# A new order of the work between the attention and the first groups of the state-space block

## The edit

TensorE now turns the normalised tiles among the products with `w_concat`: each turned tile is written into PSUM in the order time by batch, and after four tiles ScalarE and VectorE each take the four banks in four contiguous passes of 128x512 (`x_half`). The scale of each row is made per tile with Ln and Exp on ScalarE instead of a square root and a reciprocal. The value products of the first half use four PSUM banks, five of them run before the parameters are ready, and one convolution runs inside the parameters' wait on ScalarE. The low halves of the first half's values (`vl`) are made by POOL, in a multiply and a subtract, instead of by VectorE. The coefficients of unit 0 have a buffer of their own (`coef0`), so those of unit 1 are spread ahead of the groups; `early_h` and `early_l` lie elsewhere. The scaling of group 0's norms (`scaled`) comes after a quarter of unit 1's recurrence, and in group 1 all four `bc` products come before the spreading of unit 2. The second half's values keep their order.

```diff
+VBANK = ((0, 1, 4, 5), (4, 5))
...
-        early_h, early_l = (psi_all[1][:, k * 1024:(k + 1) * 1024].bitcast(F16).rearrange("p (c t) -> p c t", c=DC)
-                            for k in range(2))
+        spare = (TH + 1) * 2 * NS
+        coef0 = psi_all[0][:, spare:plane].rearrange("p (j t s) -> p j t s", j=2, t=TH)
+        early_h, early_l = (psi_all[0][:, plane + spare + k * 1024:plane + spare + (k + 1) * 1024].bitcast(F16).rearrange(
+            "p (c t) -> p c t", c=DC) for k in range(2))
...
+            for v in range(VC):
+                pool.wait_ge(s_vhi, v + 1)
+                wait(pool, s_vlo, v - 1)
+                link(nc.gpsimd.tensor_scalar(t2[:, v % 2, :], val[:, v, :], XS, 0.0, ALU.mult, ALU.add))
+                nc.gpsimd.tensor_tensor(vl[:, v, :], t2[:, v % 2, :], vh[:, v, :], ALU.subtract).then_inc(s_vlo, 1)
...
+            def cat(t):
+
+                if t == 0:
+                    weights_there(pe, 1)
+                pe.wait_ge(s_oh, 2 * t + 2)
+                pe.wait_ge(s_ol, 2 * t + 2)
+                wait(pe, s_x1, t - 1)
+                w_hi, w_lo = (w[:, 1, :].rearrange("p (c n) -> p c n", c=DC) for w in (wh, wl))
+                k = 0
+                for a, b in ((oth, w_hi), (oth, w_lo), (otl, w_hi)):
+                    for c in range(DC):
+                        last = mm(bank(cat_bank(t)), a[:, c, t * P:(t + 1) * P], b[:, c, :], start=(k == 0), stop=(k == 3 * DC - 1))
+                        k += 1
+                last.then_inc(s_y, 1)
+
+            def turn(t):
+
+                half, i = divmod(t, 4)
+                pe.wait_ge(ln_sems[2][2], t + 1)
+                if half and i == 0:
+                    pe.wait_ge(ln_sems[2][4], 4)
+                    pe.wait_ge(ln_sems[2][5], 4)
+                for c in range(DC):
+                    last = mm(bank(4 + c).rearrange("p (t b) -> p b t", b=HB)[:, 2 * i:2 * i + 2, :], xn_b[:, t % 2, c * P:(c + 1) * P],
+                              ident[:, :], start=True, stop=True)
+                last.then_inc(ln_sems[2][3], 1)
 
...
-            pe.wait_ge(s_x1, 8)
-            layer_norm(2)
-            pe.wait_ge(ln_sems[2][4], 4)
-            pe.wait_ge(ln_sems[2][5], 4)
-            layer_norm(3)
+            def value(hf, v):
+
+                if v == 0:
+                    if hf == 0:
+                        pe.wait_ge(ln_sems[2][4], 4)
+                        pe.wait_ge(ln_sems[2][5], 4)
+                    else:
+                        pe.wait_ge(s_yv, NG)
+                        pe.wait_ge(s_lg, NG)
+                        pe.wait_ge(s_xld, 32)
+                if hf == 0 and v in (0, 1):
+                    pe.wait_ge(s_x1, 7 + v)
+                if hf == 0 and v == 2:
+                    pe.wait_ge(ln_sems[3][4], 4)
+                    pe.wait_ge(ln_sems[3][5], 4)
+                wait(pe, s_cv, 8 * hf + v - len(VBANK[hf]) + 1)
+                wide(hf, 0, v, bank(VBANK[hf][v % len(VBANK[hf])]), s_vp)
+
+            def dt_turn():
+
+                pe.wait_ge(s_pdr, 1)
+                pe.wait_ge(s_pvfree, B)
+                for b in range(HB):
+                    bp, e = divmod(b, 2)
+                    last = mm(ps[T * e:T * e + T, 2, 64 * bp:64 * bp + 64], one_batch(cp[0:64, 1, :], b),
+                              ident[0:64, 0:64], start=True, stop=True)
+                last.then_inc(s_dt, 1)
+
+            for t in range(3):
+                cat(t)
+            for t in range(5):
+                turn(t)
+                cat(t + 3)
+            turn(5)
             params(0)
+            turn(6)
+            value(0, 0)
+            turn(7)
+            value(0, 1)
             params(1)
+            value(0, 2)
+            value(0, 3)
+            value(0, 4)
+            dt_turn()
+            for m in range(4):
+                spread(0, m)
+            for v in range(5, VC):
+                value(0, v)
+            for m in range(4):
+                spread(1, m)
             for hf in range(2):
-                wait(pe, s_yv, NG * hf)
-                for v in range(VC):
-                    wait(pe, s_cv, 8 * hf + v - 1)
-                    if v == 0:
-                        if hf == 0:
-                            pe.wait_ge(s_pe1, 4)
-                        else:
-                            pe.wait_ge(s_lg, NG)
-                            pe.wait_ge(s_xld, 32)
-                    wide(hf, 0, v, bank(4 + v % 2), s_vp)
-                    if hf == 0 and v == 1:
-                        pe.wait_ge(s_pdr, 1)
-                        for b in range(HB):
-                            bp, e = divmod(b, 2)
-                            last = mm(ps[T * e:T * e + T, 0, 64 * bp:64 * bp + 64], one_batch(cp[0:64, 1, :], b),
-                                      ident[0:64, 0:64], start=True, stop=True)
-                        last.then_inc(s_dt, 1)
-                        pe.wait_ge(ln_sems[3][4], 4)
-                        pe.wait_ge(ln_sems[3][5], 4)
-                        for m in range(4):
-                            spread(0, m)
+                if hf:
+                    for v in range(VC):
+                        value(hf, v)
...
+                    first = hf == 0 and g == 1
...
+                    if first:
+                        bc(g, 1)
+                        bc(g, 2)
+                        bc(g, 3)
...
-                    bc(g, 1)
+                    if not first:
+                        bc(g, 1)
                     if u is not None:
                         for m in range(2, 4):
                             spread(u, m)
-                    bc(g, 2)
-                    bc(g, 3)
+                    if not first:
+                        bc(g, 2)
+                        bc(g, 3)
                     ss(g)
-                    if hf == 0 and g == 0:
-                        pe.wait_ge(s_utc, 1)
-                        for m in range(4):
-                            spread(1, m)
...
+            def scale_row(t):
+
+                act.wait_ge(ln_sems[2][0], t + 1)
+                link(f(std[:, t:t + 1], rstd[:, t:t + 1], ACT.Ln))
+                f(rstd[:, t:t + 1], std[:, t:t + 1], ACT.Exp, scale=-0.5).then_inc(ln_sems[2][1], 1)
+
+            def x_half(half, c):
+
+                act.wait_ge(ln_sems[2][3], 4 * half + 4)
+                f((xbh, early_h)[half][:, c, :], ps[:, 4 + c, :], ACT.Copy, scale=XS).then_inc(ln_sems[2 + half][4], 1)
 
...
-                if m == 0:
-                    wait(act, s_rec, 2 * TH * u)
+                if m == 0 and u > 1:
...
-                dst = coef[:, j, :, :].rearrange("p t (g b) -> p g t b", b=HB)[:, 2 * gp:2 * gp + 2]
+                dst = (coef if u else coef0)[:, j, :, :].rearrange("p t (g b) -> p g t b", b=HB)[:, 2 * gp:2 * gp + 2]
...
-            layer_norm(2, xbh)
-            layer_norm(3, early_h)
-            nc.scalar.preload_act_table_set("natural_log_exp_and_others")
+            def last_tap(hf, v):
+
+                n = len(VBANK[hf])
+                act.wait_ge(s_vp, 8 * hf + v + 1)
+                wait(act, s_silu, 8 * hf + v - n + 1)
+                f(raw[:, v % n, :], ps[:, VBANK[hf][v % n], :], ACT.Copy, scale=conv_w[:, v, 3:4]).then_inc(s_cm, 1)
+
+            def silu(hf, v):
+
+                act.wait_ge(s_cv, 8 * hf + v + 1)
+                f(val[:, v, :], raw[:, v % len(VBANK[hf]), :], ACT.Silu, bias=conv_b[:, v:v + 1], scale=UNS).then_inc(s_silu, 1)
+                act.wait_ge(s_silu, 8 * hf + v + 1)
+                f(vh[:, v, :], val[:, v, :], ACT.Copy, scale=XS).then_inc(s_vhi, 1)
+
+            for t in range(5):
+                scale_row(t)
+            for c in range(DC):
+                x_half(0, c)
+            for t in range(5, 8):
+                scale_row(t)
             params(0)
+            act.wait_ge(s_wlo, PIECES - 2)
+            last_tap(0, 0)
+            for c in range(DC):
+                x_half(1, c)
+            last_tap(0, 1)
             params(1)
+            last_tap(0, 2)
+            last_tap(0, 3)
+            act.wait_ge(s_prod, 1)
+            link(f(prod_inv, prod[:, HB:HB + HT], ACT.Ln))
+            f(prod_inv, prod_inv, ACT.Exp, scale=-1.0).then_inc(s_inv, 1)
+            act.wait_ge(s_inv, 1)
+            for e in range(2):
+                own = slice(32 * e, 32 * e + 32)
+                f(growth[0:32, e, :], prod[own, 0:HT], ACT.Copy)
+                last = f(growth[64:96, e, :], prod_inv[own, :], ACT.Copy)
+            last.then_inc(s_grow, 1)
+            act.wait_ge(s_dt, 1)
+            f(dtt, ps[:, 2, 0:256].rearrange("p (b h) -> p b h", b=4), ACT.Copy, scale=-1.0).then_inc(s_dtc, 1)
+            for m in range(4):
+                spread(0, m)
+            for v in range(VC):
+                silu(0, v)
+                if v + 4 < VC:
+                    last_tap(0, v + 4)
+            for m in range(4):
+                spread(1, m)
             for hf in range(2):
-                def last_tap(v):
-
```

(205 more changed lines are left out.)

16 lines of the change are left out of this document (6 added, 10 removed).

## The program it belongs to

```python
x = x + xattn(layernorm(x), ctx, ctx, w_q, w_kv, w_concat)     # x: 16 batches, 64 tokens, 512 wide
x = x + block(layernorm(x), W_in, dw_weight, dw_bias, W_bc, W_out, skip, A_log, dt_bias)
x = x + ffn(layernorm(x), prototypes, B, A, bias, temp)

def block(x, ...):                                             # DI = 1024, 32 heads, 32 states
    proj = x @ W_in.T
    gate, value_raw = proj[..., :DI], proj[..., DI:2 * DI]
    params = proj[..., 2 * DI:].reshape(B, T, H, 2)
    value = silu(dw_bias + causal_conv4(value_raw, dw_weight))
    dt = clip(softplus(params[..., 0] + dt_bias), 1e-4, 0.1)
    kd = 0.5 * sigmoid(params[..., 1])
    bc = (value @ W_bc.T).reshape(B, T, H, 4, N)
    bc = bc / (norm(bc, axis=-1) + 1e-8)                       # Bz, Bx, Cz, Cx
    for t in range(T):                                         # per head and state
        S = 1 / (1 + dt * kd + dt * dt * exp(A_log))
        z = S * (z - dt * exp(A_log) * s + dt * Bz * u)
        s = s + dt * z + dt * Bx * u
        y = Cz . z + Cx . s
    return ((y + skip * value) * silu(gate)) @ W_out.T
```

## Where the time went without the edit

| | |
|---|---|
| median of 3 runs | 1499.44 us (1494.76 to 1505.37) |
| profiled execution | 1493.38 us, span 1491.6 us |
| granted TensorE clock, mean | 0.917 |
| PE busy | 1312.0 us (88%) |
| DVE busy | 1000.6 us (67%) |
| ACT busy | 609.7 us (41%) |
| POOL busy | 225.2 us (15%) |
| POOL multiply 128x1024 (L461), mean of one | 1056 ns |
| POOL subtract 128x1024 (L465), mean of one | 2148 ns |

### Its profile

How to read it: one execution, slowest core, us unless ns; L and a number is a source line. 1 busy time by engine, 2 the same in 40 slices (tenths; PEclk the granted TensorE clock), 3 DMA queues, 4 the chain that set the end, 5 groups by cost and what they waited for, 6 DMA issues and landing times.

```text
span 1491.6 us, 27057 instructions
## 1 busy us (share of the span) xinstructions
PE 1312.0 (88%) x11442; PEld 615.8 (41%) x11442; DVE 1000.6 (67%) x1654; ACT 609.7 (41%) x1076; POOL 225.2 (15%) x170
## 2 busy tenths in 40 slices
PE   4799999999999999935859999997989999998788
PEld 3343434434344443322324554454434455454343
DVE  7766677676767777467866688877545777546642
ACT  5255555555556564445413333332234232332220
POOL 5576445454400000000000000000000000000000
PEclk9699999999999999967878999998999999998889
DMA  7868655565522200000213433333123343332101
GB/s 261 319 244 316 249 203 202 202 220 200 199 104 89 118 2 1 2 28 29 70 44 110 111 121 93 108 113 112 63 81 121 100 121 117 97 124 90 60 15 43
DMA packets 52632, 182.62 MB, mean 122 GB/s; under 512 B 6496, under 2 KB 6880, under 8 KB 50464
## 3 DMA queue, kind: packets, MB, share of 16 engines
q1 hardware_dynamic: 50928, 178.58, 34.7%
q0 software_dynamic: 576, 2.10, 0.4%
q10 hardware_dynamic: 1008, 0.23, 0.1%
HBM read 148.37 MB, written 32.51 MB: 121 GB/s over the span
## 4 chain that ended last, share of the span: by engine, by line
PE 66%; DVE 23%; ACT 4%; DMA 3%; issue 3%; SPq 1%; DVEq 0%; ACTq 0%
PE ps L752 14%; PE ps L593 13%; PE ps L533 6%; PE ps L580 6%; PE ps L564 6%; PE ps L676 4%; PE ps L791 3%; PE ps L882 3%; DVE arena L1505 3%; DVE arena L1502 3%; DMA arena<-norm_rows 2%; DVE arena L1310 2%; PE ps L946 1%; DVE arena L1340 1%; PE ps L659 1%
## 5 line engine op out<-in xcount | busy, mean ns | idle before, releaser
L1340 DVE TENSOR_REDUCE arena<-ps 128x1 f32<-128x802 f32 x256 | 248.4, 989 | 146.0 <-PE ps L564 144.5
L1051 ACT ACTIVATE arena<-ps 128x512 f32<-128x512 f32 (+1 forms) x416 | 228.7, 596 | 162.3 <-PE ps L580 160.2
L752 PE MATMUL ps<-arena,wh 128*128 128x512 f16 x1024 | 255.1, 406 | 10.5 <-ACT arena L1137 10.5
L752 PEld LDWEIGHTS ps<-arena,wh 128*128 128x128 f16 x1024 | 104.0, 104 | 144.8 <-issue 31.8
L580 PE MATMUL ps<-arena 104*128 104x512 f16 (+1 forms) x416 | 156.7, 388 | 0.3 <-ACT arena L1051 0.3
L593 PE MATMUL ps<-arena 128*32 128x256 f32 (+1 forms) x1664 | 134.2, 394 | 3.9 <-DVE arena L1359 3.9
L564 PE MATMUL ps<-arena 96*128 96x401 f16 x512 | 133.6, 345 | 4.6 <-issue 2.9
L593 PE MATMUL ps<-arena,ones 128*32 128x256 f32 (+1 forms) x1664 | 129.3, 383 | 0.0
L752 PE MATMUL ps<-arena,wl 128*128 128x512 f16 x512 | 121.0, 379 | 0.0
L465 POOL TENSOR_TENSOR wl<-wst,wh 128x1024 f16<-128x1024 f32 x50 | 107.4, 2148 | 4.2
L533 PE MATMUL ps<-arena 128*64 128x400 f32 (+1 forms) x512 | 103.5, 551 | 1.9 <-DVE arena L1322 1.6
(11 more groups left out here) (233 smaller groups left out, 1665.7 us busy)
## 6 DMA issues: line engine op xcount, KB each, us to landing
arena<-in_ctx SPq DMA_DIRECT2D x16, 3202.0 KB, 11.8
wst<-in_w SPq DMA_DIRECT2D x52, 512.0 KB, 7.4
wh<-w SPq DMA_DIRECT2D x46, 512.0 KB, 3.6
wl<-w SPq DMA_DIRECT2D x46, 512.0 KB, 4.5
arena<-norm_rows SPq DMA_DIRECT2D x64, 256.0 KB, 4.9
w<-wh SPq DMA_DIRECT2D x48, 256.0 KB, 4.2
w<-wl SPq DMA_DIRECT2D x48, 256.0 KB, 5.2
norm_rows<-arena SPq DMA_DIRECT2D x16, 256.0 KB, 2.0
```

Source lines behind the costliest of these rows:

```text
L752: last = mm(bank(j), a[:, c, j % 2, :], b[:, c, :], start=(k == 0), stop=(k == 3 * VC - 1))
L1051: f(pr[k % 2][0:nk, 512 * q:512 * q + 512], ps[0:nk, n % 2, :], ACT.Exp, scale=SC).then_inc(s_exp, 1)
L1340: V.tensor_reduce(mxp[:, n // 2, n % 2:n % 2 + 1], ps[:, o:o + 2, 0:KB], AX.XY, ALU.max).then_inc(s_itemfree, 1)
```

## Expected

Between the attention and the second group, TensorE waits on a chain through VectorE and ScalarE. Groups start 26 us sooner and group 0's kernels 41 us sooner, so 1499.4 - 40 gives about 1460 us, range 1449 to 1476.

## Timing with the edit

New time over old: 0.977, so faster.

The changed kernel takes 1464.83 us (median of 4 runs, 1461.18 to 1466.06) against 1498.61 us (median of 4, 1494.76 to 1505.37): ratio 0.977, 95% interval 0.9742 to 0.9798. It is 33.8 us faster. The profiled execution took 1461.18 us, with a span of 1457.8 us, 33.8 us less than the 1491.6 us of before.

The account below looks back on a forecast made before the run.

Parts of the forecast that it names:

- The new passes take 0.7 us and the parameters start at 664 us: Layer norm: contiguous 128x512 passes cost about 0.7 us, half hidden among concat products; VectorE begins parameters at 664 instead of 683.4 us.
- The coefficients follow 18 us later, the groups at 704 us: Ahead of the groups: parameters take 18 us, coefficients spread at about 683 us, groups start at 704 instead of 729.65 us.
- POOL's low halves are hidden behind ScalarE's silus: First half's values: ScalarE's silus set the pace at about 2.1 us each; POOL's low halves, 1.7 us, are hidden.
- Unit 1's steps no longer wait, and the norms travel while they run: First groups: VectorE scales group 0's norms at about 732 us, then does 24 steps until 749 while norms travel 11 us.
- The kernels of group 0 start at 762 us instead of 803, 41 us sooner: First groups: determinant and vectors take 13 us, so group 0's kernels start at about 762 us instead of 803.
- TensorE has done group 1's products by 753 us in either order: TensorE in the first groups: group 1's products are done by 753 us, whichever order is used.
- What is gained is kept: Behind the start of group 0's kernels: groups run as before, TensorE 96% busy, so the gain stays.
- The slower end: Transposes' strided PSUM writes and POOL beside busy VectorE cost several times their price, TensorE's clock at half: about 1505 us; slower 0.03.

## Review

### Why the prediction was right, and what was mis-sized

The change made the kernel 33.8 us faster (1498.61 to 1464.83 us), where 40 us were forecast. The main cause is the removal of waits between the engines in the stretch between the attention and the second group, in two parts of about equal size, each shown by undoing it alone (15.8 and 15.9 us by the medians):

- The groups start 20.3 us sooner (729.65 to 709.36 us). With the layer norm's old way of writing put back alone, all of that is gone. Before, ScalarE (2.5 us a pass) and VectorE (1.4 us a half pass) wrote float16 with a step of 16 bytes, to bring turned tiles into the order time by batch; now TensorE writes that order into PSUM while it turns, and the passes of 128x512 take 0.6 and 0.7 us. With only that writing put back, the parameters started at 690.2 us instead of 667.1, which is later than before the change (683.4), the groups at 732.4, and the kernel took 1480.7 us (2.9 us of that lateness in its trace lie in the attention). So the scattered writing cost more within the new order than within the old one. With only the turns put back behind all products with `w_concat`, the parameters started 3 to 5 us later. The per-tile scale and the early value products were not undone alone.
- At the edge to the groups VectorE no longer waits 10.0 us for the coefficients of the recurrence's unit 1 and 8.7 us for the norms' way through DRAM. With the coefficients, the scaling of the norms and the order of group 1's products as before, and all else changed, the kernel took 1480.75 us, and the first vectors came 16.8 us later. With only the one shared buffer of coefficients put back they came 6.6 us later, with only the order of group 1's products put back no later. The early scaling of the norms was not undone alone; the 10.2 us that are left (an estimate by subtraction, which takes the pieces to add up) are its share or that of the pieces together.

Step by step:

- *The new passes take 0.7 us and the parameters start at 664 us.* The passes are right, 0.6 and 0.7 us; the start was 667.1. TensorE has products, turns and values in one queue: the last tile was turned at 657.4 us, behind twelve value products, the passes that waited for it ended at 661.6, and the second half's parameter products started at 661.7. The turns themselves had become twice as long, 1.05 us a tile at full clock where the transposes of before took about 0.53, an estimated 4 us more for eight tiles, which the forecast does not mention.
- *The coefficients follow 18 us later, the groups at 704 us.* The first took 19.6 us, as a convolution of 2.3 us lies in it, and the groups started at 709.4, which is 5.4 us late. Of these, 3.1 us were there when the parameters started, 0.6 us came on the way to the coefficients and 1.7 us between them and the groups. So the start of the parameters is the term that was mis-sized most.
- *POOL's low halves are hidden behind ScalarE's silus.* They are not. POOL took 1.95 us a value, and ScalarE only 1.28 us for each of the last four (forecast: 1.7 and 2.1 us), so POOL ended at 709.25 us, 3.9 us behind ScalarE's last high half (705.3), and TensorE started the groups with it. POOL also held VectorE up: recurrence operations of 0.29 us took 1.2 us beside POOL's subtract of 1.15 us and 0.66 us beside its multiply of 0.62 us, and seven of them took from 703.2 to 709.4 us where 0.33 us each would be 2.3 us, a loss of 3.9 us. In the Trainium skill, "SBUF — State Buffer", section "SBUF: two separate sides", VectorE with two operands in SBUF and a GpSimd operation that reads SBUF take turns at a shared pair of ports, each holding it for a whole instruction; the equal durations in this trace agree. The convolutions, which read one operand from PSUM, kept 0.73 us each beside POOL. Nothing was lost in the end, as VectorE waited 5.1 us for the norms anyway: with the low halves made by VectorE the time was 1462.6 us against 1464.8, within their intervals. So this part of the change brings nothing.
- *Unit 1's steps no longer wait, and the norms travel while they run.* Right. The norms were scaled 28.9 us after the groups' start where 28 were forecast; VectorE waited 5.1 us for them instead of 7, as its steps had ended 8 us late at 733.2 (the later start, and POOL's 3.9 us); then came 24 steps in 15.6 us, and the norms were read without a wait at 757.1.
- *The kernels of group 0 start at 762 us instead of 803, 41 us sooner.* They started at 768.4, of which 5.4 us are the groups' later start. But 803 is not their start before the change: the chain is at the last operation on the vectors there, which ended at 804.2, and the kernels started at 806.9. Like for like the forecast was 42 to 45 us and the measured gain 38.4 us at the kernels, 36.3 us at VectorE. That slip brought the forecast 1 to 4 us nearer to the result, which is luck.
- *TensorE has done group 1's products by 753 us in either order.* Wrong. With the old order put back it sat idle 17.3 us until 758.4, because the spreading of unit 2 waited for unit 1's last step, and started the first kernel products at 779.5 us instead of 768.4. That this step failed hardly counts, as the chosen order avoids it, and even with the old order the fourth group came only 2.9 us later: TensorE did without 2.8 us of waits for VectorE and ran at a granted clock of 0.98 instead of 0.91.
- *What is gained is kept.* Right: the masking of group 0 came 36.3 us sooner, of the fourth group 35.2, of the last 34.8, and the end 33.8.
- *The slower end: strided PSUM writes and a costly POOL.* The stepped writes cost nothing, 1.05 us for a tile with a step or without; the turning in its new form costs about 0.5 us more a tile. POOL's cost was real and 4 us large, and fell into a wait.

### What to carry to other kernels

When data has to be reordered between engines, ask which of them can write with a step at no price: here TensorE's turning into PSUM could, and ScalarE's and VectorE's float16 writes to SBUF took four times as long. Price the instruction that makes the new order as well: here it took twice the time of the one it replaced. Read a chain that passes between engines for its waits, and start what has a long way (norms through DRAM, coefficients through two engines) ahead of the work that can run meanwhile; a second buffer of coefficients was worth 6.6 us at the first vectors. When a forecast subtracts two times, take both at the same instruction. Before work is moved to POOL, look whether VectorE's operations beside it have both operands in SBUF, and whether VectorE would wait later in any case.

### What the runs showed of the hardware that was not expected

- Float16 written to SBUF with a step of 16 bytes from 128x512 in PSUM: ScalarE 2.3 us instead of 0.52 (9.25 against 2.07 us for four), VectorE, which also reads its second operand with that step, 2.3 instead of 0.62 (9.22 against 2.49 us). In the Trainium skill, "Advanced Engine Details and Errata", section "Memory Cachelines", an SBUF line has 16 bytes and needs two hits for full speed; these four-fold times agree with it. The same section says that any pattern in PSUM that is not contiguous slows matmuls significantly. Here it did not: float32 turning matmuls of 128x128 that wrote PSUM with a step of 32 bytes took the same 1.05 us for eight as those that wrote adjoining words, and for these the measurement decides.
- A recurrence operation of 128x128 with both operands in SBUF took 1.21 us instead of 0.29 beside a POOL subtract, four times its time, and at once 0.29 when POOL had ended.
- Turning a float32 tile of 128x512 took TensorE about 0.53 us (1.06 us for two) with `nc.tensor.transpose` (four records) and 1.05 us as products with the identity (eight records), both at 0.13 us a record.
- TensorE's time in the groups is not fixed by its work. In the same 100 us behind group 0's masking its clock was granted at 0.98 in the one kernel in which it never waited for VectorE there, at 0.95 in the kernel before (1.6 us of such waits), and at 0.91 in the six others (1.4 to 3.4 us). And behind the masking of the tenth group the same sixteen products took 5.30 us at a fallen clock in the four kernels in which TensorE had just waited 0.46 to 0.79 us for that masking, and 3.62 us in the four in which it had waited at most 0.36 us. No run changed such a wait alone, so that it brings the fall is not shown.
